# A four-layer graph network on one core: query stack loads in four pairs, last key splits on VectorE, key stores awaited later

**Trace summary.** How to read it: one execution, slowest core, us unless ns; L and a number is a source line. 1 busy time by engine, 2 the same in 40 slices (tenths; PEclk the granted TensorE clock), 3 DMA queues, 4 the chain that set the end, 5 groups by cost and what they waited for, 6 DMA issues and landing times. The chain is left out here.

```text
span 1976.0 us, 43645 instructions
## 1 busy us (share of the span) xinstructions
PE 1577.4 (80%) x8528; PEld 992.3 (50%) x8577; DVE 1439.2 (73%) x3748; ACT 1225.3 (62%) x3012; POOL 1029.5 (52%) x1371
## 2 busy tenths in 40 slices
PE   2677776799999898999998938787787787777774
PEld 0233332356555564666665626555565565555552
DVE  7999998644565564333344659889899889899885
ACT  6788887533455332222222359888888888898871
POOL 5644554522454442110134367777777777777770
PEclk9555555999999998999998969999999989999995
DMA  4000000210111124101026464555554555555540
GB/s 163 0 0 0 0 0 16 58 38 28 49 53 48 54 58 136 28 28 36 28 73 131 115 198 145 165 156 151 170 165 142 170 151 157 169 151 157 168 127 18
DMA packets 195400, 182.80 MB, mean 93 GB/s; under 512 B 73341, under 2 KB 167422, under 8 KB 195070
## 3 DMA queue, kind: packets, MB, share of 16 engines
q1 hardware_dynamic: 165758, 101.21, 17.7%
q0 software_dynamic: 29568, 80.78, 14.1%
HBM read 145.35 MB, written 32.87 MB: 90 GB/s over the span
## 5 line engine op out<-in xcount | busy, mean ns | idle before, releaser
L1709 POOL DMA_INDIRECT counts<-keys_values,a_index x596 | 564.2, 947 | 181.6 <-issue 162.1
L997 PE MATMUL z_bank<-y_parts,counts 128*128 128x384 bf16 (+1 forms) x3658 | 643.0, 328 | 1.2 <-DVE y_parts L1357 0.6
L997 PEld LDWEIGHTS z_bank<-y_parts,counts 128*128 (+1 forms) x3658 | 358.7, 98 | 229.0 <-issue 5.8
L444 POOL TENSOR_TENSOR key_low_build<-iota_b_build,src_cols_build 128x768 bf16<-128x768 bf16 x102 | 155.1, 1521 | 148.4 <-DVE flat_build L524 128.9
L1762 ACT ACTIVATE counts<-counts,a_five 128x512 f32<-128x512 f32 x300 | 214.3, 714 | 7.3
L1755 ACT ACTIVATE counts<-score_bank,a_five 128x512 f32<-128x512 f32 x300 | 201.4, 671 | 24.3 <-PE score_bank L1934 17.0
L1248 DVE TENSOR_REDUCE z_sum<-z_bank 128x128 f32<-128x384 f32 x150 | 83.6, 557 | 177.4 <-PE z_bank L997 173.2
L2202 DVE SCALAR_TENSOR_TENSOR counts<-counts,counts_bank 128x512 f32<-128x512 f32 x300 | 193.3, 679 | 7.7 <-ACT counts L1762 7.1
L1956 PEld LDWEIGHTS acc_bank<-counts 128*128 128x128 f32 x1232 | 172.2, 197 | 48.7 <-issue 32.9
L1871 PE MATMUL aq_bank<-counts 126*128 126x128 bf16 x616 | 61.5, 223 | 161.0 <-DVE counts L2176 147.6
L1898 PE MATMUL value_bank<-counts 128*128 128x512 f32 x350 | 183.7, 645 | 1.3
(11 more groups left out here) (248 smaller groups left out, 2842.5 us busy)
## 6 DMA issues: line engine op xcount, KB each, us to landing
counts<-group_rel_rows SPq DMA_DIRECT2D x26, 768.0 KB, 4.7
self_term<-s_out SPq DMA_DIRECT2D x150, 64.0 KB, 1.6
s_in<-self_term SPq DMA_DIRECT2D x150, 64.0 KB, 1.8
counts<-keys_values,a_index POOLq DMA_INDIRECT x596
residual<-x_in SPq DMA_DIRECT2D x75, 64.0 KB, 1.6
dense_counts<-counts SPq DMA_DIRECT2D x1, 4800.0 KB, 14.4
counts<-key_parts_turned SPq DMA_DIRECT2D x50, 96.0 KB
counts<-dense_counts SPq DMA_DIRECT2D x25, 192.0 KB
```

What stands on the lines that cost most here:

```text
L444: nc.gpsimd.tensor_tensor(square[:, g.slot(), :, :].rearrange("p (h c) n -> p h c n", h=2)[:, :, 0:BY_POOL, :], place.unsqueeze(1).unsquee ...
L997: return nc.tensor.matmul(bank(p, dt)[:, 0:width], counts[:, bass.ds(dt.value(P) + source * NA, P)], y3[(p - 1) % 2][:, source, 0:width], ...
L1709: nc.gpsimd.indirect_dma_start(rows_kv[:, j, c, :], None, v.kv, bass.IndirectOffsetOnAxis(column, 0)).then_inc(gathered[j], 16)
```

**Starting point.**

- time, median of 3 runs: 1978.7 us (1976.74 to 1980.4)
- the profiled execution: 1978.04 us, span 1976.0 us
- granted TensorE clock, mean: 0.881 of full speed
- PE busy: 1577.4 us (80%), 8528 instructions
- DVE busy: 1439.2 us (73%)
- ACT busy: 1225.3 us (62%)
- POOL busy: 1029.5 us (52%)
- SyncE's DMA queue (q1): 165758 packets, 101.21 MB, 17.7% of 16 engines
- store of one 64 KB tile (self term), issue to landing: 1.6 us, median
- pass 6 ends, attention's first DMA is issued: 1153.64 us from the span's start

**Task.**

```python
edge_index = jnp.stack([src, dst])
h = jnp.maximum(_layernorm(x), 0.0); x = x + _L0_gnn_ref(h, edge_index, ...)
h = jnp.maximum(_layernorm(x), 0.0); x = x + _L1_gnn_ref(h, edge_index, ...)
h = jnp.maximum(_layernorm(x), 0.0); x = x + _L2_gnn_ref(h, src, dst, ...)
h = jnp.maximum(_layernorm(x), 0.0); x = x + _L3_gnn_ref(h, src, dst, ...)

def _L3_gnn_ref(x, src, dst, Wq, bq, Wk, bk, Wv, bv, Wo, bo, gamma1, beta1, gamma2, beta2):
    Q = (x @ Wq + bq).reshape(n, H, DH)
    K = (x @ Wk + bk).reshape(n, H, DH)
    V = (x @ Wv + bv).reshape(n, H, DH)
    score = jnp.exp(jnp.clip(jnp.sum(K[src] * Q[dst], axis=-1) / np.sqrt(DH), -5.0, 5.0))
    wV = jax.ops.segment_sum(V[src] * score[..., None], dst, num_segments=n)
    z = jax.ops.segment_sum(score, dst, num_segments=n)
    attn = (wV / (z[..., None] + 0.001)).reshape(n, D)
    h = layer_norm(x + attn, gamma1, beta1)
    return h + jax.nn.relu(layer_norm(h, gamma2, beta2) @ Wo + bo)
```

**Modification.** The eight loads of the query stack are issued in four pairs, behind steps 9, 10, 11 and 23 of pass 6 instead of all behind step 11; the wait for the turned query stores and for the tile sums stands ahead of the first pair. The stack lies 64 columns further on, and the wait for the sums is for one tile more. In pass 6 VectorE takes over from GpSimd the split of the turned keys of tiles 22, 23 and 24, at the end of its steps 26, 27 and 28. SyncE no longer waits at the end of pass 6 for the stores of the turned keys (and not a second time for those of the turned queries): it waits for the key stores in the attention, ahead of its first load of a key tile.

```diff
-STACK_AT = NT - H
+STACK_AT, SPILL = NT - H, NP - NA
...
-        v.query_stack = counts[:, STACK_AT * NA:NT * NA].rearrange("p (h n) -> p h n", n=NA)[:, :, 0:DN]
+        v.query_stack = counts[:, STACK_AT * NA + SPILL:NT * NA + SPILL].rearrange("p (h n) -> p h n", n=NA)[:, :, 0:DN]
+        v.kT_st = [ctx.enter_context(nc.semaphore(f"keys_turned_st{i}")) for i in range(2)]
...
-        kT_st, qT_st, qT_rest, stack_ld = sems("kT_st"), sems("qT_st"), sem("qT_rest"), sem("stack_ld")
+        kT_st = v.kT_st
+        qT_st, qT_rest, stack_ld = sems("qT_st"), sem("qT_rest"), sem("stack_ld")
...
+        SPLIT_BY_DVE = 3
...
-            def load_stack():
-
-                sp.wait_ge(dense_st, 16)
-                (nth(S_IN, 6, Num(DT - 1)) + 1).count(sp, z_ready)
-                for d in range(DT - 2, DT):
-                    Num(d).landed(sp, qT_st)
-                for b in range(H):
+            STACK_STEPS = (DT + PEELED - 2, DT + PEELED - 1, DT + PEELED, NT - 2)
+
+            def load_stack(first):
+
+                if first == 0:
+                    sp.wait_ge(dense_st, 16)
+                    (nth(S_IN, 6, Num(DT)) + 1).count(sp, z_ready)
+                    for d in range(DT - 2, DT):
+                        Num(d).landed(sp, qT_st)
+                for b in range(first, first + 2):
                     part = b // PARTS
                     sp.dma_start(v.query_stack[b * DH:b * DH + DH, :, :], query_rows_turned[part * DH:part * DH + DH, :, :]).then_inc(stack_ld, 16)
...
-                    if p == 6 and not by_edge and dt.k is None and dt.c == DT + PEELED:
-                        load_stack()
+                    if p == 6 and not by_edge and dt.k is None and dt.c in STACK_STEPS:
+                        load_stack(2 * STACK_STEPS.index(dt.c))
...
-            for sem_, n in ((kT_st, Num(NT - 1)), (qT_st, Num(DT - 1))):
-                for back in range(len(sem_)):
-                    (n - back).landed(sp, sem_, held)
             sp.wait_ge(stack_ld, 16 * H)
...
-                if p == 6 and not by_edge:
+                if p == 6 and not by_edge and (dt.k is not None or dt.c < NT - SPLIT_BY_DVE):
                     (dt + 1).count(pool, kT_part_ready)
...
+            def split_turned(d):
+
+                dve.wait_ge(kT_split, d)
+                dve.wait_ge(kT_part_ready, d + 1)
+                parts = kT_part[:, d % 2, :, :]
+                chain.step(nc.vector.tensor_tensor(kT_rest, kT[:, d % 2, :], parts[:, 0, :], ALU.subtract))
+                chain.step(nc.vector.tensor_copy(parts[:, 1, :], kT_rest))
+                nc.vector.tensor_tensor(parts[:, 2, :], kT_rest, parts[:, 1, :], ALU.subtract).then_inc(kT_split, 1)
+                dve.wait_ge(kT_split, d + 1)
...
                     if p == 6:
                         stage(lambda d: biased(p, d), dt, last + 1)
+                    if p == 6 and not by_edge and dt.k is None and dt.c - 4 >= NT - SPLIT_BY_DVE:
+                        split_turned(dt.c - 4)
...
-        holes = [Room(counts, (STACK_AT + n) * NA + DN) for n in range(H)]
+        holes = [Room(counts, (STACK_AT + n) * NA + SPILL + DN) for n in range(H)]
...
             sp.dma_start(rel_cols[:, SKIP * GC:NC], v.rel_cols[:, SKIP * GC:NC]).then_inc(cols_ld, 16)
+            for back in range(2):
+                Num(NT - 1 - back).landed(sp, v.kT_st)
             load_tile(Num(0))
```

**After the run.** New time over old: 0.997, so close to no change.

The changed kernel takes 1974.15 us (median of 8 runs, 1971.72 to 1976.8) against 1978.99 us for the kernel before in the same series: a ratio of 0.997 with a 95% interval of 0.9961 to 0.998, 4.8 us less. Taken again later beside other kernels it was 1973.07 against 1978.83 us, ratio 0.9965 (0.9952 to 0.9979). The forecast was 1971.3 us, 7.4 us less, in a range of 1967.5 to 1976.0.

What follows compares the result with a forecast made beforehand. Pass 6 was taken to run at TensorE's pace, about 5.0 us a tile, except at the stack load: 11.4 - 3.5 - 0.5 = 7.4 us off 1978.7, or 1971.3 us, range 1967.5 to 1976.0.

Steps and rivals of the forecast that it cites:

- what the stop cost: Pass 6 at the stack load: TensorE waits 8.97 us through ScalarE; eleven tiles take 66.5 us, not 55.1, costing about 11.4 us.
- What the pairs leave: Steps 10 and 11: SyncE waits about 1.6 us for a query store, runs some 3 us late; 3.5 us stall left.
- the slower case: Three consecutive pairs stop TensorE each step and drop its clock, 12 us; end loses 2.5 us: about 1982 us; slower 0.03.
- The end of the pass: End of pass 6: last stores about 1 us later, dropped key-store wait pays; with fourth pair's traffic 0.5 us lost.
- The attention unchanged: The attention after pass 6 should not change.

**Why the prediction was right, and which term was too small.**

The main cause of the gain is that TensorE's stop at the query stack load became shorter: the tiles of pass 6 lost 11.0 us beyond their usual 5.05 us each before, nearly all at that stop, and 4.9 us after. This loss is called the stall. With the pairs alone, and everything at the end of the pass as before, the ratio was 0.9967 (0.9955 to 0.9979), the whole of the change's 0.997; with the changes at the end alone and all eight loads in one place it was 1.0004 (0.9995 to 1.0013).

**Where the pass was bound, and what the stop cost (forecast: 11.4 us).** The place and the size were right, one step of the path was not. Measured from one tile's sum to the next the stop cost 11.0 us (the forecast took 5.01 us for a tile that takes 5.05); with the load taken out of the kernel before the ratio was 0.9948, some 10 us. The forecast had TensorE wait, through ScalarE, for VectorE, which waited 8.36 us for the self term behind the loads. In the trace of the kernel before another path ends the stop:

```profile
1073.24 0.37 SPq L768 DMA_DIRECT2D attention_input<-h  x1
...
1081.57 0.49 ACT L1184 ACTIVATE h<-x_in,stat 128x128 f32<-128x128 f32 x1 [12.81 <-DMA attention_input<-h]
...
1084.20 0.49 ACT L1184 ACTIVATE h<-x_in,stat 128x128 f32<-128x128 f32 x1 [1.06 <-DVE stat L1292]
```

ScalarE stood for 12.81 us, until an h store issued behind the eight loads had landed, and TensorE ran on at 1082.20 with the h that ScalarE wrote at 1081.57. VectorE's late result, from 1081.04 on, leads only to the h after it, at 1084.20. So it is the late h store that stops TensorE, before the change as after it.

**What the pairs leave (forecast: 3.5 us).** The mechanism held, the size did not: 4.9 us in one profile, 5.1 us in another. The forecast was that the first pair waits about 1.6 us for a query store, that SyncE then runs late, and that late h stores stop ScalarE and through it TensorE. The trace shows 1.55 us of wait, 6.22 us of ScalarE's time behind an h store and 2.14 us of TensorE's. The 4.9 us lie in two places: 4.0 us at tiles 12 and 13, held up by what stands behind the first two pairs, and most of the rest between tiles 14 and 15. Two things were missing in the term:

- The bytes. The wait was only a part: with an eighth of the bytes and all waits and issues in place the stall was 2.1 us; with the first three pairs one step later, so that the first waits for no query store, 2.9 us. Putting the pairs elsewhere within the step gave 3.9 us, because then the query stores were late instead of the h stores. The Trainium skill says that descriptors start in order within one queue of one DMA engine (DMA: Bandwidth & Descriptors, section "Two DMAs through the same engine are not ordered"); that stores issued behind a pair land late agrees with it: a query store right behind a pair held ScalarE for 3.8 and 4.0 us.
- A second stop, which does not need the stack. Between tiles 14 and 15 the changed kernel loses 0.7 us, and with no stack load at all 0.98 us are lost there, where ScalarE waits for a query store. What makes that store late is open; with four more steps unrolled and one load a step it was gone.

TensorE's clock, which the forecast put into the slower case only, is not a third. Behind the 2.14 us stop it fell to half and the tile lost 4.04 us; with GpSimd splitting all keys a stop of 2.26 us was not followed by a fall and the tile lost 2.71 us. But there TensorE stood again for the next late h, and the two tiles together lost 4.2 us, against 4.0 us with the fall.

**The end of the pass (forecast: 0.5 us lost).** Right, and by the parts: from the last sum to the attention 15.42 us after, 14.99 before, 0.4 us lost. VectorE's split of tile 22 stands behind its bias addition for tile 24, and the last key store came 5.36 us behind that addition instead of 4.05. The later wait for the key stores gave back 1.0 us. With GpSimd splitting all tiles the stretch was 14.06 us; with VectorE's split ahead of the addition, 14.24 us. One part I had not seen: the late store of tile 22's keys also held ScalarE for 2.49 us, since tile 24 uses the same buffer.

**The attention unchanged.** Right: 822.6 us against 822.4 us.

**The sum.** 7.4 us were forecast; the profiles have 11.0 - 4.9 - 0.4 = 5.7 us and the spans 5.8 us; the medians have 4.8 us in one series and 5.8 us in the other. The term that was off, the stall left behind, was 1.4 us too small; the stop itself was taken 0.4 us too large.

**What beats both.** One load in each of eight steps, with the last one step earlier, four more steps unrolled and GpSimd splitting all keys: the tiles lose 0.14 us, it is 13.98 us from the last sum to the attention, and the time is 1966.67 us against 1978.83 us before and 1973.07 us for the change on the same chip. How much of this the unrolling gives by itself was not measured.

**What to carry to other kernels.**

A bulk load put into the queue of a paced pipeline delays whatever is issued behind it, loads and stores alike, and the engines that wait for those stores stop the one that sets the pace; divide it until a step's share fits into the slack of a step (here one load of eight, not two, with four more steps unrolled), rather than looking for a better place in the step. Price a stop of TensorE by the distance between tiles, not by its idle time, and over all tiles until the late stores have caught up: a tile that loses less may hand the loss to the next one. Look for what released the engine that stopped, not for the longest wait beside it: VectorE's 8.36 us were in the trace, but it was the h store that held ScalarE. When work moves to a faster engine, look at what stands ahead of it in that engine's order: a split that took VectorE under 1 us still ended later than GpSimd's, because it stood behind an operation that waited for TensorE.

**What the runs showed of the hardware that was not expected.**

TensorE's clock can fall behind a short stop, and need not. Behind stops of 2.14, 2.00, 2.13 and 2.20 us (the change in two profiles, the pairs alone, and the split ahead of the bias addition) the granted clock fell to 0.50, 1.2 GHz, for about 3.4 us; behind one of 2.26 us, at the same tile, and one of 2.03 us (the pairs within the step, GpSimd splitting) it stayed at 1.00, 2.4 GHz. The stop's length does not tell the one case from the other. With the pairs behind the same steps the tile took 8.9 to 9.1 us where the clock fell and 7.8 us where it did not, but that tile and the next together took 14.1 to 14.2 us and 14.3 us: as far as the one profile without the fall can tell, the slow stretch filled time in which TensorE would have stood for the next late h. Behind the 8.97 us stop of the kernel before, the clock was at 0.50 until about 1085.9 us, some 3.7 us of work at half speed; there the next tile gave nothing back, and the stop cost 11.0 us. The Trainium skill names the same two levels (TensorE: Matmul & The Clock Gate, "What's actually happening"), and all windows shown here agree with it: they read 0.50 or 1.00, or lie across a change.

The DMA issue on SyncE is not always short: most take 0.33 to 0.45 us, but single ones took 1.0 to 1.9 us (the h store at 1060.63, 1.74 us; a key store at 1079.96, 1.20 us), in the kernel without any stack load too (1.12 us). In all five profiles with the first pair behind step 9, one of the issues right behind that pair took 1.6 to 1.9 us, so a part of SyncE's lateness there is such an issue. What lengthens them was not tried.
